# A state-space scan in a four-layer tower: the stage ahead of it reordered, and a quarter of one product moved to Pool

**Trace summary.** One profiled execution on the slowest core, in us unless ns is written; L12 is line 12 of the kernel. 1 busy time (PEld: TensorE's weight loads), 2 busy tenths in 40 slices (PEclk: granted clock), 3 DMA queues, 4 the chain that ended last, 5 costly groups with the idle time before them and its releaser, 6 DMA issues. The chain is left out here.

```text
span 956.2 us, 15226 instructions
## 1 busy us (share of the span) xinstructions
PE 811.3 (85%) x5078; PEld 504.5 (53%) x5079; DVE 485.2 (51%) x1067; ACT 328.7 (34%) x699; POOL 250.2 (26%) x224
## 2 busy tenths in 40 slices
PE   6889667899999999996957787887964699999994
PEld 5645444466666666664513232474544366666663
DVE  2977966222222222227699999356696322222224
ACT  3543211222222222221566566343321233333330
POOL 0006611111111111201066667043340122222210
PEclk9999759899999999998779999987997799999997
DMA  9533010004342452006500000000001166101004
GB/s 387 217 149 118 3 45 16 17 23 154 110 154 77 165 194 91 22 17 217 214 1 0 0 1 1 1 1 0 3 3 45 67 208 222 63 33 33 33 23 143
DMA packets 18253, 78.11 MB, mean 82 GB/s; under 512 B 2432, under 2 KB 9600, under 8 KB 12704
## 3 DMA queue, kind: packets, MB, share of 16 engines
q1 hardware_dynamic: 13792, 65.44, 18.7%
q0 software_dynamic: 4416, 12.06, 3.8%
HBM read 68.32 MB, written 9.18 MB: 81 GB/s over the span
## 5 line engine op out<-in xcount | busy, mean ns | idle before, releaser
L390 PE MATMUL ps<-big 128*128 (+1 forms) x554 | 251.0, 603 | 5.2 <-ACT big L931 3.6
L390 PE MATMUL ps<-big,fm 128*128 x736 | 166.7, 380 | 1.4 <-ACT fm L950 0.8
L390 PEld LDWEIGHTS ps<-big 128*128 128x128 f32 x554 | 103.4, 194 | 121.1 <-issue 121.1
L390 PEld LDWEIGHTS ps<-big,fm 128*128 128x128 f32 x736 | 136.3, 190 | 18.5 <-issue 1.9
L1169 POOL DMA_INDIRECT token_y<-rows,dest x46 | 45.4, 987 | 354.4 <-DVE rows L1488 354.4
L1185 POOL TENSOR_TENSOR fm<-rows,big 128x1024 f32<-128x1024 f32 x32 | 76.0, 2375 | 62.1 <-DVE fm L1709 27.9
L955 ACT ACTIVATE fm<-ps,eb_now 128x128 f32<-128x128 f32 x184 | 52.7, 370 | 113.3 <-PE ps L605 113.3
L1476 DVE TENSOR_SCALAR big<-ps 128x512 f32<-128x512 f32 x46 | 31.8, 691 | 117.1 <-PE ps L390 117.1
L1488 DVE COPY rows<-ps 128x256 f32<-128x256 f32 x46 | 19.5, 425 | 125.4 <-PE ps L390 125.4
L943 ACT ACTIVATE big<-big 128x512 f32<-128x512 f32 x46 | 29.0, 629 | 154.4 <-DVE big L1476 154.4
L1709 DVE TENSOR_TENSOR_SCAN fm<-ps,fm 128x512 f32<-128x512 f32 x64 | 74.8, 1209 | 3.6 <-ACT ps L1058 0.8
(11 more groups left out here) (235 smaller groups left out, 1086.4 us busy)
## 6 DMA issues: line engine op xcount, KB each, us to landing
big<-moe_gu SPq DMA_DIRECT2D x8, 2048.0 KB, 8.1
big<-moe_dn SPq DMA_DIRECT2D x16, 1024.0 KB, 5.1
big<-x SPq DMA_DIRECT2D x8, 1024.0 KB, 13.0
big<-moe_up SPq DMA_DIRECT2D x8, 1024.0 KB, 5.0
fm<-token_y SPq DMA_DIRECT2D x8, 512.0 KB, 5.5
l_c<-l_w SPq DMA_DIRECT2D x1, 3106.0 KB, 26.5
sorted_x<-rows SPq DMA_DIRECT2D x4, 512.0 KB, 2.9
ga_c<-ga_w SPq DMA_DIRECT2D x1, 1912.5 KB, 31.9
```

The source lines that it names most:

```text
L390: return nc.tensor.matmul(o, a, b, start=start, stop=stop_, **kw)
```

**Starting point.**

- time, median of 3 runs: 956.18 us (953.75 to 961.23)
- the profiled execution: 958.27 us, its span 956.2 us
- granted TensorE clock, mean of the span: 0.925
- PE, busy: 811.3 us (85%)
- DVE, busy: 485.2 us (51%)
- ACT, busy: 328.7 us (34%)
- POOL, busy: 250.2 us (26%)
- the 64 half scans (L1709): 484.0 to 597.6 us of the span

**Task.**

```python
def s6(u, xproj_w, dt_w, dt_b, A_log, D_p):
    x_dbl = u @ xproj_w.T
    dt, Bm, Cm = jnp.split(x_dbl, [DT_RANK, DT_RANK + DSTATE], axis=-1)
    dt = jax.nn.softplus(dt @ dt_w.T + dt_b)
    A = -jnp.exp(A_log)

    def step(h, inp):
        dt_t, B_t, C_t, u_t = inp
        dA = jnp.exp(dt_t[..., None] * A)
        h = dA * h + (dt_t * u_t)[..., None] * B_t[:, None, :]
        y = jnp.einsum('bdn,bn->bd', h, C_t)
        return (h, y)
    ...
    return ys.transpose(1, 0, 2) + u * D_p
...
xn = rmsnorm(x, norm_w)
v = silu(xn @ v_w.T + v_b)
mx = silu(s6(xn, xproj_w, dt_w, dt_b, A_log, D_p))
```

**Change tried.**

- End of the expert layer: the second half's adds are split by choice, with the normalization `ya` of the first half between them; the reciprocal root of the second half is made for `ya` first and for `xh` after it, and `xh` of the second half is normalized later, behind the first value rows.
- Value rows: tiles 0 to 3 are computed by TensorE between and behind the two projections `xproj`, ahead of the projection of dt; tiles 4 to 7 around the first spreads of B. VectorE takes them in pairs, the last pair behind dt*u.
- Softplus: the exponential of A moves ahead; Abs and exponential alternate in four pieces; both logarithms come before the copy of B; the second logarithm goes to PSUM, dt of block 1 stays there for dt*u and is copied to SBUF by ScalarE in the first round.
- Rounds: ScalarE copies the last 256 columns of C to SBUF, Pool multiplies the last 256 columns of the states with them, VectorE the first 768 with C in PSUM. TensorE, and the scan two rounds on, wait for both products; VectorE's product also waits for ScalarE's copy.

```diff
@@ -201,6 +201,8 @@
         sel = sb("sel", 2 * NS, dt=BF16)
         b_all = [big[:, tail + c:tail + c + TOK] for c in (0, 1920)]
         rest = big[:, tail + 1920 + TOK:tail + 1920 + 2 * TOK]
+        DVE_C = 3 * TOK // 4
+        c_last = [big[:, tail + TOK + c:tail + TOK + c + TOK - DVE_C] for c in (0, TOK - DVE_C)]
 
         def part(tensor, where, name, k=None, rows=P):
             a, b = where[name]
@@ -268,10 +270,10 @@
             sem(n) for n in ("comb_turned", "comb_copied", "bias_filled", "bias_added"))
 
         gv_filled, gv_done, xd_filled, xd_copied = (sem(n) for n in ("gv_filled", "gv_done", "xd_filled", "xd_copied"))
-        dt_filled, dt_abs, dt_log, dt_relu, dt_ready, dtu_ready, a_exp, a_ready = (
-            sem(n) for n in ("dt_filled", "dt_abs", "dt_log", "dt_relu", "dt_ready", "dtu_ready", "a_exp", "a_ready"))
-        xd_split, b_spread, b_copied, c_spread, decay, b_used, c_used, scanned, y_summed = (
-            sem(n) for n in ("xd_split", "b_spread", "b_copied", "c_spread", "decay", "b_used", "c_used", "scanned", "y_summed"))
+        dt_copied, dt_filled, dt_abs, dt_log, dt_relu, dt_ready, dtu_ready, a_exp, a_ready = (
+            sem(n) for n in ("dt_copied", "dt_filled", "dt_abs", "dt_log", "dt_relu", "dt_ready", "dtu_ready", "a_exp", "a_ready"))
+        xd_split, b_spread, bc_copied, c_spread, decay, b_used, c_times, scanned, y_summed = (
+            sem(n) for n in ("xd_split", "b_spread", "bc_copied", "c_spread", "decay", "b_used", "c_times", "scanned", "y_summed"))
         y_ready, mx_ready, zr_filled, zr_done, qk_cols, u_filled, u_done = (
             sem(n) for n in ("y_ready", "mx_ready", "zr_filled", "zr_done", "qk_cols", "u_filled", "u_done"))
         g_pre, u_gate = sem("g_pre"), sem("u_gate")
@@ -300,6 +302,14 @@
         def out_count(n, b, count):
 
             return 16 * (n * ((STEPS + 1 - b) // 2) + count)
+
+        def b_copies(i):
+
+            return i + 1 if i <= 2 else 2 * i - 1
+
+        def c_copies(i):
+
+            return min(2 * i + 4, KD * NS + 1 + i)
 
         NORM_SCALE = {1: (w0["gamma"], w0["beta"]), 2: (ga["norm"], None), 3: (w1["g1"], w1["b1"]), 4: (w1["g2"], w1["b2"])}
 
@@ -730,6 +740,13 @@
             shared_down(0)
             experts(0)
 
+            def value_rows(t):
+                if t >= 2:
+                    pe.wait_ge(gv_done, t - 1)
+                for k in range(KD):
+                    last = mm(ps[:, C_ALL + t % 2, 0:D], xc[:, k, P * t:P * t + P], ga["v"][:, k, :], k == 0, k == 1)
+                last.then_inc(gv_filled, 1)
+
             for half in range(2):
                 turn_half(2, half)
                 if half == 0:
@@ -738,22 +755,20 @@
                 for k in range(KD):
                     last = mm(ps[:, 6 + half, :], ga["xproj"][:, k, :], xc[:, k, HALF * half:HALF * half + HALF], k == 0, k == 1)
                 last.then_inc(xd_filled, 1)
+                value_rows(2 * half)
+                value_rows(2 * half + 1)
             pe.wait_ge(xd_copied, 2)
             for dk in range(KD):
                 for half in range(2):
                     mm(ps[:, 2 * dk + half, :], dtw[:, P * dk:P * dk + P], xd[0:DTR, HALF * half:HALF * half + HALF],
                        True, True).then_inc(dt_filled, 1)
 
-            def value_rows(t):
-                if t >= 2:
-                    pe.wait_ge(gv_done, t - 1)
-                for k in range(KD):
-                    last = mm(ps[:, C_ALL + t % 2, 0:D], xc[:, k, P * t:P * t + P], ga["v"][:, k, :], k == 0, k == 1)
-                last.then_inc(gv_filled, 1)
-
             def sum_states(i):
-                pe.wait_ge(c_used, i + 1)
+                pe.wait_ge(c_times, 2 * (i + 1))
                 n = i % NS
+                if i == 0:
+                    pe.wait_ge(dtu_ready, 2)
+                    pe.wait_ge(dt_copied, 1)
                 if i == NS:
                     pe.wait_ge(y_ready, 2)
                 for half in range(2):
@@ -767,25 +782,26 @@
                               xd_parts[:, HALF * half:HALF * half + HALF], True, True)
                 last.then_inc(full, 1)
 
-            for t in range(HT):
-                value_rows(t)
+            value_rows(4)
+            value_rows(5)
             pe.wait_ge(xd_split, 1)
             pe.wait_ge(dt_relu, 4)
-            pe.wait_ge(dt_abs, 4)
+            pe.wait_ge(dt_abs, 7)
             spread(0, B_ALL, b_spread)
-            for t in range(HT, T):
-                value_rows(t)
+            value_rows(6)
+            pe.wait_ge(bc_copied, b_copies(0))
+            spread(1, B_ALL, b_spread)
+            value_rows(7)
             pe.wait_ge(gv_done, T)
             spread(NS, C_ALL, c_spread)
-            for i in (1, 2):
-                pe.wait_ge(b_copied, i)
-                spread(i, B_ALL, b_spread)
+            pe.wait_ge(bc_copied, b_copies(1))
+            spread(2, B_ALL, b_spread)
             for i in range(KD * NS):
                 if i:
-                    pe.wait_ge(c_used, i)
+                    pe.wait_ge(c_times, 2 * i)
                     spread(NS + i % NS, C_ALL, c_spread)
                 if i + 3 < KD * NS:
-                    pe.wait_ge(b_copied, i + 3)
+                    pe.wait_ge(bc_copied, b_copies(i + 2))
                     spread((i + 3) % NS, B_ALL, b_spread)
                 if i:
                     sum_states(i - 1)
@@ -1024,6 +1040,7 @@
             shared_silu(3)
 
             act.wait_ge(w_ga, 16)
+            nc.scalar.activation(avec[:, :], ga["A"], ACT.Exp).then_inc(a_exp, 1)
             take_cols(2)
             for half in range(2):
                 act.wait_ge(xd_filled, half + 1)
@@ -1031,28 +1048,37 @@
 
             for j in range(4):
                 act.wait_ge(dt_filled, j + 1)
-                last = nc.scalar.activation(fm[:, HALF * j:HALF * j + HALF], ps[:, j, :], ACT.Abs, bias=ga["dtb"][:, j // 2:j // 2 + 1])
-                last.then_inc(dt_abs, 1)
-            act.wait_ge(dt_abs, 4)
-            nc.scalar.activation(avec[:, :], ga["A"], ACT.Exp).then_inc(a_exp, 1)
-            link(nc.scalar.activation(fm[:, 0:2 * TOK], fm[:, 0:2 * TOK], ACT.Exp, scale=-1.0))
+                o = fm[:, HALF * j:HALF * j + HALF]
+                nc.scalar.activation(o, ps[:, j, :], ACT.Abs, bias=ga["dtb"][:, j // 2:j // 2 + 1]).then_inc(dt_abs, 1)
+                act.wait_ge(dt_abs, 2 * j + 1)
+                nc.scalar.activation(o, o, ACT.Exp, scale=-1.0).then_inc(dt_abs, 1)
+            act.wait_ge(dt_abs, 8)
+            nc.scalar.activation(fm[:, TOK * 2:TOK * 3], fm[:, 0:TOK], ACT.Ln, bias=1.0).then_inc(dt_log, 1)
+            act.wait_ge(dt_relu, 2)
+            nc.scalar.activation(ps[:, 0:2, :].rearrange("p b n -> p (b n)"), fm[:, TOK:2 * TOK], ACT.Ln, bias=1.0).then_inc(dt_log, 1)
             act.wait_ge(b_spread, 1)
-            nc.scalar.copy(b_all[0], ps[:, B_ALL:B_ALL + 2, :].rearrange("p b n -> p (b n)")).then_inc(b_copied, 1)
-            for dk in range(KD):
-                nc.scalar.activation(fm[:, TOK * (2 + dk):TOK * (3 + dk)], fm[:, TOK * dk:TOK * dk + TOK], ACT.Ln, bias=1.0).then_inc(dt_log, 1)
-            act.wait_ge(a_ready, 1)
+            nc.scalar.copy(b_all[0], ps[:, B_ALL:B_ALL + 2, :].rearrange("p b n -> p (b n)")).then_inc(bc_copied, 1)
             def copy_b(i):
                 act.wait_ge(b_spread, i + 1)
                 if i >= 2:
                     act.wait_ge(b_used, i - 1)
-                nc.scalar.copy(b_all[i % 2], ps[:, B_ALL:B_ALL + 2, :].rearrange("p b n -> p (b n)")).then_inc(b_copied, 1)
-
+                nc.scalar.copy(b_all[i % 2], ps[:, B_ALL:B_ALL + 2, :].rearrange("p b n -> p (b n)")).then_inc(bc_copied, 1)
+
+            def copy_c(i):
+                act.wait_ge(c_spread, i + 1)
+                if i >= 2:
+                    act.wait_ge(c_times, 2 * (i - 1))
+                nc.scalar.copy(c_last[i % 2], ps[:, C_ALL + 1, DVE_C - HALF:HALF]).then_inc(bc_copied, 1)
+
+            act.wait_ge(a_ready, 1)
             later = "p (b s) -> p b s"
             for i in range(KD * NS):
                 dk, n = i // NS, i % NS
                 for half in range(2):
-                    if i % NS == 0:
-                        act.wait_ge(dt_ready, dk + 1)
+                    if i == 0:
+                        act.wait_ge(dt_ready, 1)
+                    if i == NS:
+                        act.wait_ge(dt_copied, 1)
                     if i:
                         act.wait_ge(scanned, 2 * (i - 1) + half + 1)
                     nc.scalar.activation(ps[:, DECAY + half, :].rearrange(later, s=S)[:, :, 1:S],
@@ -1060,8 +1086,13 @@
                                          scale=avec[:, NS * dk + n:NS * dk + n + 1]).then_inc(decay, 1)
                 if i == 0:
                     copy_b(1)
+                    act.wait_ge(dtu_ready, 2)
+                    nc.scalar.copy(dt[:, 1, :], ps[:, 0:2, :].rearrange("p b n -> p (b n)")).then_inc(dt_copied, 1)
+                else:
```

(78 more changed lines are left out.)

**Forecast.** VectorE was taken to bound the steady scan, the chain through ScalarE the stretch ahead. 8 us over 32 states plus a first scan 5 us earlier made 13 us off 956.2: 943 us, range 937 to 952.

**Outcome.** Run time went down by 1.2%.

The changed kernel takes 944.6 us (median of 4 runs, 942.76 to 944.67), the kernel before 954.96 us (4 runs on the same chip). The ratio is 0.9875, with a 95% interval of 0.9844 to 0.9906: 1.25% faster. The profiled executions have spans of 956.2 and 942.8 us. The profiled execution of the kernel before took 958.27 us, 3.3 above its median.

A forecast was written before the change was run, and what follows sets the result against it.

The forecast's parts named there:

- VectorE bounds them, 0.26 us less per state, 8 us in all: Steady scan: VectorE keeps 768 of 1,024 columns of the product with C, 938 ns, saving 8 us over 32 states.
- Pool's quarter adds 0.6 to 0.7 us and stays below the period: Scan rounds: Pool's 2.35 us plus its quarter of the product makes about 3.0 us, below the new 3.28 us period.
- handovers that stretch the period to 3.8 us: Rival, scan rounds: engines waiting for one another cost 8 us over 32 states, kernel 959 us; no separate chance given.
- the logarithm comes 4 us earlier: Ahead of the scan: exponential in pieces between Abs steps, logarithms not waiting for B's copy; 4 us, value rows' 1.8 already deducted.
- the second dt*u falls from 3.25 to 1.2 us with one operand in PSUM: Ahead of the scan: this product, 3.25 us beside Pool's work, should take 1.2 us with one operand in PSUM.
- value rows 2 and 3, now ahead of the projection of dt, cost 1.8 us: TensorE ahead of the scan: these rows cost 1.8 us, already set against the 4 us earlier logarithm.
- 2.0 less 0.8: Logarithm to first scan: second dt*u falls from 3.25 to 1.2 us, less 0.8 us of value rows behind it.

**Why the prediction was right, and where it was off.**

The forecast was 943 us, range 937 to 952; the kernel took 944.6. The main cause of the gain is twofold, and each part was measured alone. With Pool's quarter of the product alone the kernel took 946.9 us instead of 955.15, with the reordered stage ahead of the scan alone 947.7 us. In the traces the rounds shrank by 7.3 us (116.6 to 109.3) and the way from the experts' first add to the first scan by 5.9 us (44.1 to 38.2); the rest stayed within 0.4 us. These 13.2 us are the 13 us of the forecast, but the medians lie only 10.4 us apart (954.96 and 944.6). The forecast took its 13 us off 956.2 us; off the median of 954.96 they would have given 942. Part of the closeness of the total is luck. The stretch ahead of the first add, which no edit touches, took 436.4 to 440.1 us in the profiles; why is open.

**The rounds, forecast: VectorE bounds them, 0.26 us less per state, 8 us in all.** The mechanism is right, the sum a little too large. The product on 768 columns took 930 ns (forecast 938, before 1,196), and the steady period fell from 3.54 to 3.27 us. 31 such steps would give 8.2 to 8.4 us; from the first scan to the last it was 7.3, and the end brought almost nothing more, because the last product waited 1.27 us for ScalarE's copy of C. Between the scans two places cost most of the rest. The first six scans lie 16.5 us apart instead of 17.4, a gain of 0.9 us where five steady rounds would give 1.35. Of this 0.3 us is the step from the first scan to the second, 2.90 us instead of 2.60: it is 2.89 with the reordered stage alone and 2.60 with Pool's quarter alone, so it belongs to the reordering. And behind the sum of the first 16 states two rounds of the changed kernel took 3.33 and 3.69 us, the second with 0.51 us of waiting for ScalarE's decay. ScalarE has one more copy, of 0.37 us, in each round; without that copy, in the kernel with the reordered stage alone, the same two rounds took 3.54 us each. But the period is longer there too, so that this copy is why is not shown.

**Forecast: Pool's quarter adds 0.6 to 0.7 us and stays below the period.** Right, with the cost a little above: 0.73 us, and 2.35 + 0.73 = 3.08 us of 3.27. The limit lies close by. With half of the product on Pool, VectorE had 0.27 us less to do per round and yet the period was back at 3.54 us: Pool had work almost all the time (2.34 + 1.26 us, less a small overlap in the records) and the scans waited 15.4 of 100 us for it.

**The rival, handovers that stretch the period to 3.8 us: did not happen.** No idle time stands before VectorE in the steady rounds. In one of them C's copy was made at 521.97 us, Pool's product began at 522.50 and VectorE's at 523.24, neither waiting for it.

**Ahead of the scan, forecast: the logarithm comes 4 us earlier.** Right: counted from the experts' first add it starts 4.4 us earlier (31.5 us instead of 36.0). Putting the copy of B back ahead of the logarithms moved the first scan 3.9 us later: ScalarE then waited 2.82 us for B's spread and 1.01 us for its copy, while everything the logarithm needs was there by then.

**Forecast: the second dt*u falls from 3.25 to 1.2 us with one operand in PSUM.** Right: 1.23 us, and with the logarithm back in SBUF 3.25 us again, and the first scan 2.0 us later. The cause is that Pool and VectorE took turns when both had their operands in SBUF. The Trainium skill, page GPSIMD Engine Reference, section 8, Key points, says that GpSimd shares its SBUF interfaces with VectorE and contends with instructions that have two SBUF inputs. The trace agrees: 3.25 us beside Pool with two SBUF inputs, 1.23 us with one, and Pool's own instruction 3.18 and 2.35 us.

**Forecast: value rows 2 and 3, now ahead of the projection of dt, cost 1.8 us, already taken off those 4 us: the term that was mis-sized.** The first Abs of softplus did come 1.85 us later, counted from the first add (25.17 us against 23.32), but not through these two rows alone. With them put back behind the projection, the time from ScalarE's second copy of xd (the projection that dt is made from) to the first Abs fell from 2.78 to 1.80 us: they cost 1.0 us, although TensorE works 1.89 us on them, since part of the rest fills its wait for that copy. The other 0.87 us lay ahead of the copy (22.39 us from the first add instead of 21.52). It is not in every pair: with Pool's quarter alone, where that stage is as before, the copy came 22.03 us after the first add and the first Abs 23.82, with the reordered stage alone 22.08 and 24.87. So 1.8 came out of one pair of profiles partly by luck.

The credit side was missing as well. With rows 2 and 3 behind the projection, dt was projected 1.0 us sooner and the first scan still came 0.6 to 1.0 us later. VectorE, which takes these rows ahead of max(x, 0), then waited 1.28 us for one and began the sum for dt 2.11 us after the logarithm had ended, instead of 0.13 us. Whether the rows would be as good behind the projection if VectorE also took them later, as in the kernel before, is open. The stage gained 5.9 us and not 5 because the logarithm came 4.4 us earlier instead of 4, and the way from it to the first scan shrank by 1.5 us (8.15 to 6.65) where the forecast had 2.0 less 0.8.

**What to carry to other kernels.**

Find the engine whose work fills the period of a loop, move work off it until the next engine's sum is just below the period, and stop there: a quarter moved gained 0.27 us per round, a half gave all of it back. When work is moved to the front of a chain, count which engine would have waited for it at its old place, and how much of it fills a wait at the new one: of 1.89 us of TensorE's work, 1.0 us showed. And if two engines work on SBUF at the same time in a critical stretch, look whether one operand can stay in PSUM: a product of 1.2 us had been costing 3.25.

**What the runs showed of the hardware.**

When both had two operands in SBUF, Pool and VectorE took turns, as their ends tell. VectorE's sum, already running when Pool began, kept its 1.22 us; Pool ended 2.19 us after it (3.18 us instead of 2.35), and VectorE's next product 1.09 us after Pool (3.25 us instead of 1.23). The scans, with one operand in PSUM, were untouched by Pool: 1,210 ns in the changed kernel, where Pool is busy 88 of 100 us, and 1,209 before, where it is busy about 65.

Pool's product took 0.73 us for 256 columns, 1.26 for 512 and 2.35 for 1,024: doubling costs less than double. Doubling the quarter's price would have been 0.2 us too much per round.

A switch of ScalarE's tables took 1.31 us in all, 1.28 of it the load: the exponential ended at 470.37, the load ran from 470.39, and the logarithm started at 471.68. The Trainium skill, page ScalarE: Activation LUTs, section What ACT_TABLE_LOAD costs, has the same 1,283 ns for the load and 1,380 ns of drain with it, about 2.66 us for a switch. No such drain shows in this trace, and here the measurement decides.
